# Degree rows by a crossbar transfer of fp16 columns instead of selector matmuls

## What was changed

The selector, its two matmuls a turn and the ScalarE operation that evicted their result go away. In their place ScalarE writes the scaled degrees (by 2048/64) and their "no edge" indicators as fp16 columns into `drow_n`, two operations on 128x16 elements, right after the first tile of the second norm; GpSimd has set the constant columns once. SyncE then issues one crossbar transpose of 128x512 fp16 at the head of each turn, for the next turn, ahead of the other transfers. `drow` and `rank` become fp16, so that the rank matmuls are fp16. The scale of Wself is now bounded by the rank rows too, which adds one ScalarE and one VectorE operation at the start; three small VectorE operations at the start become one less pair.

```diff
-        rank = sb("rank", [P, D], F32R)
+        rank = sb("rank", [P, D], F16)
...
-        sel = sb("sel", [P, 2, P], F16)
+        drow_n = sb("drow_n", [P, TILES, P], F16)
...
-        drow = sb("drow", [P, 2, W], F32R)
+        drow = sb("drow", [P, 2, W], F16)
...
+            def transpose_degrees(t):
+                sp.wait_ge(s_drow_n, t.count(2, 2))
+                sp.dma_start_transpose(out=drow[:, t.par].rearrange("p (t w) -> p t w", t=TILES),
+                                       in_=drow_n[:].rearrange("p t w -> p (t w)")).then_inc(drow_in, 16)
+
             def turn(t):
                 more2 = not is_last(t, 2)
+                if not is_last(t, 1):
+                    transpose_degrees(t.plus(1))
                 sp.wait_ge(v_h2_lo, t.count(4, 2))
...
             transpose(hTp, hn[:, 1], slice(0, TILES), hT_in)
+            transpose_degrees(Turn(0, 0))
...
-            def copy_drow(t):
-                act.wait_ge(drow_full, t.count(1, 1))
-                nc.scalar.activation(drow[:, t.par], ps(B_DROW), ACT.Relu, bias=row_bias[:],
-                                     scale=row_scale[:]).then_inc(s_drow, 1)
+            def degree_columns(t):
+
+                act.wait_ge(v_adj, t.count(4, 1))
+                wait(act, drow_in, t.count(16, 0))
+                degrees = deg[:].rearrange("p k t -> p t k").unsqueeze(2).broadcast_to([P, TILES, 2, 2])
+                columns = drow_n[:].rearrange("p t (a b) -> p t a b", b=LO)[:, :, 0:2]
+                nc.scalar.activation(columns[:, :, :, 0:2], degrees, ACT.Copy, scale=H_SCALE / ROW_SCALE).then_inc(s_drow_n, 1)
+                nc.scalar.activation(columns[:, :, :, 2:4], degrees, ACT.Relu, bias=one_edge[:],
+                                     scale=-H_SCALE / ROW_SCALE).then_inc(s_drow_n, 1)
...
                 norm1(t, 0)
+                if more:
+                    degree_columns(n)
...
-                if more:
-                    copy_drow(n)
...
-            copy_drow(first)
...
+            act.wait_ge(mx_zeros, 1)
+            nc.scalar.activation(rows_b[0:64], rows_bank, ACT.Abs, scale=ROW_SCALE,
+                                 accum_out=mx[0:64, 2, 3:4]).then_inc(s_wsum, 1)
...
+            act.wait_ge(drow_zeros, 3)
+            degree_columns(first)
             exp_scores(first)
...
-            def drow_job(t):
-                pe.wait_ge(s_adjb, t.count(1, 1))
-                group(ps(B_DROW), [(sel[:, k], adj_b[:, t.par, :, k * P:(k + 1) * P])
-                                   for k in range(2)]).then_inc(drow_full, 1)
-
...
                     t_job(n, 2)
-                    drow_job(n)
                     att_job(n)
...
-                pe.wait_ge(s_drow, t.count(1, 1))
-                if more:
-                    pe.wait_ge(s_drow, n.count(1, 1))
+                pe.wait_ge(drow_in, t.count(16, 16))
+                if more:
                     pe.wait_ge(v_a, n.count(2, 1))
```

More of the change, by code:

```diff
@@ L31 @@
 F32 = mybir.dt.float32
-F32R = mybir.dt.float32r
 F16 = mybir.dt.float16
@@ L48 @@
 H_SCALE = 2048.0
+ROW_SCALE = 64.0
 F_SCALE = 1024.0
@@ L62 @@
 B_X1 = (0, 1, 2, 3)
-B_DROW, B_ATT = 1, 2
+B_ATT = 2
 B_AGG = (4, 5, 6, 7)
@@ L191, in build @@
         rdeg_h = sb("rdeg_h", [P, 2, 2, TILES])
-        sel = sb("sel", [P, 2, P], F16)
+        drow_n = sb("drow_n", [P, TILES, P], F16)
         row_neg = sb("row_neg", [P, 1])
-        row_one = sb("row_one", [P, 1])
         row_scale = sb("row_scale", [P, 1])
-        row_bias = sb("row_bias", [P, 1])
-        drow = sb("drow", [P, 2, W], F32R)
+        one_edge = sb("one_edge", [P, 1])
+        drow = sb("drow", [P, 2, W], F16)
         a = sb("a", [P, 2 * TILES, N])
@@ L233, in build @@
         ident_ready, consts_ready, zeros_ready = sem("ident_ready"), sem("consts_ready"), sem("zeros_ready")
-        rank_zeros, sel_ready = sem("rank_zeros"), sem("sel_ready")
+        rank_zeros, drow_zeros = sem("rank_zeros"), sem("drow_zeros")
         mx_zeros, ones_ready = sem("mx_zeros"), sem("ones_ready")
@@ L251, in build @@
         x1_full = sem("x1_full")
-        drow_full = sem("drow_full")
+        drow_in = sem("drow_in")
         att_full = sem("att_full")
@@ L265, in build @@
         s_adjb = sem("s_adjb")
-        s_drow = sem("s_drow")
+        s_drow_n = sem("s_drow_n")
         s_agg_hi = sem("s_agg_hi")
@@ L472, in rest_of_constants @@
             def rest_of_constants():
-                nc.gpsimd.memset(rank[:].bitcast(F32), 0.0).then_inc(rank_zeros, 1)
+                nc.gpsimd.memset(rank[:], 0.0).then_inc(rank_zeros, 1)
                 nc.gpsimd.memset(An[:], 0.0).then_inc(consts_ready, 1)
[L475 to L479, removed]
+                nc.gpsimd.memset(one_edge[:], H_SCALE / ROW_SCALE).then_inc(drow_zeros, 1)
+                nc.gpsimd.memset(drow_n[:], 0.0).then_inc(drow_zeros, 1)
+                pool.wait_ge(drow_zeros, 2)
+                nc.gpsimd.memset(drow_n[:].rearrange("p t (a b) -> p t a b", b=LO)[:, :, 0:2, 4:7],
+                                 H_SCALE / ROW_SCALE).then_inc(drow_zeros, 1)
             def rstd_of(t, ready, signal, ln, part):
@@ L653, in turn @@
                 if isinstance(t.it, int) and t.index == 0:
-                    act.wait_ge(v_scale[2], 4)
+                    act.wait_ge(v_scale[2], 5)
                     for k, name in enumerate(("WadjT", "WrevT", "WselfT")):
@@ L703, in _ @@
             copy_tT(first, 0)
-            act.wait_ge(v_cols, 4)
-            copy_drow(first)
             second = Turn(0, 1)
@@ L951, in scales_w1 @@
                 at_least_tiny(2)
+                nc.vector.tensor_tensor(mall[:, 2, 2:3], mall[:, 2, 2:3], mall[:, 2, 3:4], ALU.max).then_inc(v_scale[2], 1)
+                dve.wait_ge(v_scale[2], 2)
                 nc.vector.tensor_scalar(bound[:, 2:5], mall[:, 2, 0:3], W_TOP, None, ALU.mult).then_inc(v_scale[2], 1)
-                powers(2, 2, slice(2, 5))
+                powers(2, 3, slice(2, 5))
             def down_scales():
-                dve.wait_ge(v_scale[2], 4)
+                dve.wait_ge(v_scale[2], 5)
                 nc.vector.tensor_scalar(down[:, 2:5], pow2[:, 2:5], 1.0 / H_SCALE, None, ALU.mult).then_inc(v_scale[2], 1)
-                nc.vector.tensor_scalar(hup[:], up[:, 4:5], H_SCALE, None, ALU.mult).then_inc(v_scale[2], 1)
-                dve.wait_ge(v_scale[2], 6)
+                nc.vector.tensor_scalar(hup[:], up[:, 4:5], ROW_SCALE, None, ALU.mult).then_inc(v_scale[2], 1)
+                dve.wait_ge(v_scale[2], 7)
             def rank_rows():
@@ L967, in rank_rows @@
                 dve.wait_ge(v_rank, 1)
-                nc.vector.tensor_tensor(rank[LO:64], rows[LO:64], rank[LO:64].bitcast(F32),
+                nc.vector.tensor_tensor(rank[LO:64], rows[LO:64], rank[LO:64],
                                         ALU.subtract).then_inc(v_rank, 1)
@@ L1039, in _ @@
             nc.vector.tensor_reduce(row_neg[:], blocks[:, 0:2, 2:4], AX.XY, ALU.add).then_inc(v_cols, 1)
-            nc.vector.tensor_reduce(row_one[:], blocks[:, 0:2, 4:7], AX.XY, ALU.add).then_inc(v_cols, 1)
-            dve.wait_ge(v_cols, 2)
-            nc.vector.tensor_tensor(row_bias[:], row_neg[:], row_one[:], ALU.add).then_inc(v_cols, 1)
+            dve.wait_ge(v_cols, 1)
             nc.vector.tensor_scalar(row_scale[:], row_neg[:], -2.0, 1.0, ALU.mult, ALU.add).then_inc(v_cols, 1)
@@ L1333, in _ @@
             t_job(first, 0)
-            pe.wait_ge(sel_ready, 2)
-            drow_job(first)
             pe.wait_ge(v_tb, 1)
@@ L1352, in _ @@
             nc.tensor.matmul(bias_bank, ones[:], b34[:], start=False, stop=True).then_inc(bias_full, 1)
-            pe.wait_ge(s_drow, 1)
             pe.wait_ge(v_scale[1], 1)
             fT_job(first)
-            pe.wait_ge(s_wsum, 3)
+            pe.wait_ge(s_wsum, 4)
             pe.wait_ge(v_W34_lo, 3)
```

## What the kernel has to compute

```python
adj = heads.astype(hs.dtype)
radj = jnp.swapaxes(adj, 1, 2)
deg = adj.sum(-1)
rdeg = radj.sum(-1)
deg_c = jnp.where(deg > 0, deg, 1.0)
rdeg_c = jnp.where(rdeg > 0, rdeg, 1.0)
ctx = jnp.matmul(adj, hs @ Wadj.T + badj) / deg_c[..., None]
ctx = ctx + jnp.matmul(radj, hs @ Wrev.T + brev) / rdeg_c[..., None]
ctx = ctx + hs @ Wself.T + bself
agg = jnp.einsum('bij,bijr->bir', adj, E[rels])
rel = agg @ Wr.T + br * deg[..., None]
...
rel = rel + ragg @ Wrr.T + brr * rdeg[..., None]
```

## Where the time went without the edit

| what | before |
|---|---|
| median of 3 runs | 751.69 us (751.37 to 753.66) |
| the profiled execution: its time, its span | 751.13 us, 749.3 us |
| TensorE matmul busy | 730.5 us (97%) |
| VectorE, ScalarE, GpSimd busy | 593.0, 362.0, 235.3 us (79%, 48%, 31%) |
| granted TensorE clock | 0.995 of full speed |
| share of TensorE in the chain that ended last | 93% |
| start of one 128x384 fp16 matmul to the next in a steady group | 0.16 us |
| selector matmuls, 128x512, busy | 9.5 us, x32 |
| rank matmuls, 128x384, busy | 24.3 us, x64, mean 421 ns |
| longest TensorE idle by releaser | 4.4 us on the splits L906, 3.1 us on the splits L900, 2.5 us at the start |

### Its profile

How to read it: one execution, slowest core, us unless ns; L and a number is a source line. 1 busy time by engine, 2 the same in 40 slices (tenths; PEclk the granted TensorE clock), 3 DMA queues, 4 the chain that set the end, 5 groups by cost and what they waited for, 6 DMA issues and landing times.

```text
span 749.3 us, 16105 instructions
## 1 busy us (share of the span) xinstructions
PE 730.5 (97%) x6461; PEld 456.1 (61%) x6461; DVE 593.0 (79%) x1490; ACT 362.0 (48%) x634; POOL 235.3 (31%) x270
## 2 busy tenths in 40 slices
PE   8988999999999999999999999999999999999888
PEld 6555656666665666666566666656666665666544
DVE  5898888788788878878887887888788778868654
ACT  5766273553627355362735536273553627334230
POOL 2441523324252332425233232523333251321210
PEclk9999999999999999999999999999999999999999
DMA  9613515253351625435152533515244450603121
GB/s 317 202 43 79 133 28 122 65 107 106 77 131 27 127 64 101 113 75 131 28 128 65 104 109 71 132 28 131 66 102 111 73 129 27 129 27 45 43 43 43
DMA packets 123804, 68.95 MB, mean 92 GB/s; under 512 B 99408, under 2 KB 120400, under 8 KB 123728
## 3 DMA queue, kind: packets, MB, share of 16 engines
q1 hardware_dynamic: 123728, 67.91, 37.6%
HBM read 30.93 MB, written 12.58 MB: 58 GB/s over the span
## 4 chain that ended last, share of the span: by engine, by line
PE 93%; DVE 5%; issue 1%; ACT 1%; POOL 0%; POOLq 0%; DVEq 0%
PE bank L1105 65%; PE bank L1179 13%; PE bank L1202 4%; PE bank L1144 3%; PE bank L1217 3%; PE bank L1172 2%; PE bank L1152 1%; PE bank L1155 1%; DVE yz_lo L900 1%; PE bank L1318 1%; PE bank L1314 1%; DVE x L796 0%; DVE st L799 0%; DVE yz_lo L906 0%; POOL rstd L483 0%
## 5 line engine op out<-in xcount | busy, mean ns | idle before, releaser
L483 POOL TENSOR_TENSOR rstd<-ve,minus_half 128x1 f32<-128x1 f32 (+1 forms) x80 | 63.9, 799 | 285.1 <-DVE ve L804 163.9
L1179 PE MATMUL bank<-WselfT_hi,h2Tp 128*128 128x384 f16 x384 | 102.0, 327 | 0.0
L503 POOL TENSOR_TENSOR x<-xin,bias 128x384 f32<-128x384 f32 x64 | 62.0, 1001 | 114.3 <-DVE Fn L862 101.2
L1105 PE MATMUL bank<-hTp,G_hi 128*128 128x512 f16 x288 | 87.3, 385 | 1.1 <-DVE hTp L755 1.1
L494 POOL TENSOR_TENSOR hn<-h,hn 128x384 f16<-128x384 f32 x60 | 53.0, 913 | 80.4 <-DVE a L828 80.4
L906 DVE SCALAR_TENSOR_TENSOR yz_lo<-bank,yz_hi 128x256 f16<-128x256 f32 (+1 forms) x128 | 63.4, 550 | 18.1 <-ACT yz_hi L670 18.1
L670 ACT ACTIVATE yz_hi<-bank 128x256 f16<-128x256 f32 (+1 forms) x128 | 51.9, 487 | 48.3 <-PE bank L1217 48.3
L647 ACT ACTIVATE yz_hi<-bank 128x512 f16<-128x512 f32 x96 | 48.7, 613 | 48.3 <-PE bank L1202 48.3
L607 ACT ACTIVATE h2n<-x,nmr,rstd 128x384 f16<-128x384 f32 x64 | 45.5, 710 | 53.6 <-DVE nmr L809 52.7
L900 DVE SCALAR_TENSOR_TENSOR yz_lo<-bank,yz_hi 128x512 f16<-128x512 f32 x96 | 58.9, 683 | 11.8 <-ACT yz_hi L647 11.8
L1105 PE MATMUL bank<-WadjT_hi,yz_hi 128*128 128x384 f16 x192 | 63.3, 330 | 4.4 <-DVE yz_lo L906 4.4
(11 more groups left out here) (176 smaller groups left out, 1625.7 us busy)
## 6 DMA issues: line engine op xcount, KB each, us to landing
xin<-in_x SPq DMA_DIRECT2D x16, 768.0 KB, 5.0
out<-x SPq DMA_DIRECT2D x64, 192.0 KB, 2.1
adj_l<-in_adj_lay SPq DMA_DIRECT2D x32, 256.0 KB, 4.1
adj_n<-in_adj_nat SPq DMA_DIRECT2D x32, 128.0 KB, 2.3
w1s<-in_w SPq DMA_DIRECT2D x3, 576.0 KB, 11.6
x<-in_w SPq DMA_DIRECT2D x3, 384.0 KB, 5.1
h2n<-in_w SPq DMA_DIRECT2D x1, 576.0 KB, 7.2
yz_lo<-in_w SPq DMA_DIRECT2D x1, 576.0 KB, 8.0
```

The lines of the kernel that those rows point to most:

```text
L483: nc.gpsimd.tensor_tensor(rstd[:, ln, part], ve[:, ln, part], minus_half[:, part], ALU.pow).then_inc(signal, 1)
L503: nc.gpsimd.tensor_tensor(x1[:, t.par, i], xin[:, t.par, i], bias0[:], ALU.add).then_inc(g_xb, 1)
L1105: last = nc.tensor.matmul(to, lhsT, rhs, start=(k == 0), stop=(k == len(products) - 1))
L1179: last = nc.tensor.matmul(ps(B_SELF[i], D), lhsT, rhs, start=False, stop=(k == len(g) - 1))
```

## Measured

Change in run time: -0.86%.

The changed kernel takes 745.98 us (median of 7 runs, 742.19 to 747.22) against 751.72 us of the kernel before on the same chip (median of 7, 750.98 to 753.78). The ratio is 0.9914, with a 95% interval of 0.9893 to 0.9935: 0.9% faster. Taken from the 751.69 us of the first measurement, the ratio gives 745.2 us. The profiled execution took 746.23 us, its span is 744.4 us against 749.3 before.

What follows compares the result with a forecast made beforehand. The prediction took TensorE to bound the kernel: 751.7 us less 11.9 (selector 6.5, rank matmuls 5.4) plus 1.5 (waits 1, start 0.5) gave 741.3 us, range 738.3 to 745.5.

Steps and rivals of the forecast that it cites:

- gives 1.5 us back: Whole run: 1 us taken off for waits met narrowly, plus 0.5 us for a later start on ScalarE.
- The selector term: TensorE's stream, each turn: removing the selector pair saves 0.43 us (0.53 less about 0.1 that stays), 6.5 us in all.
- waits that were met by a narrow margin: Scores and first adjacency job: tT copy and splits ready only 0.1 to 0.2 us ahead; 1 us taken off.
- The rank term: Rank matmuls in TensorE's stream: fp16 instead of fp32 saves 0.34 us a turn, 5.4 us in 16.
- the two that stand alone in a turn: Two rank matmuls outside the pair: fp16 saves about 0.1 us each, their fp32 weights loading slowly behind fp16 work.
- The pair: Two adjacent rank matmuls: 0.47 us falls to 0.33 us in fp16, 0.07 us saved each.
- the cost of the start on ScalarE: Start: ScalarE has about 1 us more before the first exponential, reaching TensorE in part, 0.5 us back.
- The rival: New transfer delays the h2 transpose for the self product: over 0.8 us waiting a turn, near 757 us; slower given 0.03.

## Looking back

### Why the prediction was right on the side and too large in size

The prediction was that TensorE bounds the kernel, that the change takes 11.9 us out of TensorE's stream and gives 1.5 us back, for 741.3 us with a range of 738.3 to 745.5. Measured were 745.98 us, or 745.2 us by the ratio to the kernel before (0.9914, 0.9893 to 0.9935, which is 743.6 to 746.8 us). That 745.2 lies inside the range by 0.3 us is in part luck: two of the misses below, the first turn and the clock in the last, had no term in the sum, and the range was not made for them.

**The main cause holds.** The kernel got faster because TensorE, busy for 97% of the span both before and after, has less to stream. Each of the 14 steady turns fell from 43.77 to 43.18 us, 0.59 us, 8.2 us in all. With only the rank matmuls in fp16 and the selector kept, the turn took 43.57 us. So 0.20 us of the 0.59 are the fp16 matmuls, and the other 0.39 us the two selector matmuls.

**The selector term was nearly right.** It was put at 0.43 us a turn, with up to 1 us in all taken off for waits that were met by a narrow margin. The matmuls brought 0.39: 0.09 us of switching to fp32 operands moved to the job before, as expected, and the scores became 0.05 us longer (1.55 to 1.60 us), which is probably that margin used up.

**The rank term was mis-sized.** It was put at 0.34 us a turn, 5.4 us in all, and measured 0.20 us, about 3 us. The step that failed is "the two that stand alone in a turn should give somewhat more, about 0.1 us each, as their fp32 weights load slowly behind fp16 work". The pair gave 0.14 us as forecast (0.47 to 0.33 us). The single ones gave 0.02 us each. For the one in the fp16 stream it took 0.34 us before and 0.32 after from the matmul ahead of it to the one behind it. Its weight load of 190 ns (98 in fp16) ran while the matmul ahead of it streamed. The load time itself fits a rule of the Trainium skill, "TensorE: Matmul & The Clock Gate", section "Weight-path perf modes — Fast Weight Load (FWL) and DoubleRow": the faster load is on for 128 weights of a dtype other than FP32. The trace agrees, 98 against 190 ns, and shows too that a faster load shortens the stream by next to nothing where another matmul covers it.

**The first turn was missed.** It became 0.80 us longer, where 0.77 us less was in the sum. The prediction put the cost of the start on ScalarE, about 1 us before the first exponential. That delay came (the exponential starts at 33.97 us, not 33.09), but TensorE began the first turn no later than before (43.61 us against 43.82). What cost time was left out of the sum: one VectorE operation that takes a maximum over one element a partition. It ran while GpSimd was adding, took 0.76 us and delayed the chain of scales, and TensorE waited 1.9 us for the split of W3 instead of 0.8. With that operation alone moved to a place where GpSimd was idle, it took 0.16 us, the wait was 0.7 us, the first turn 47.32 us instead of 48.52, and the kernel 743.76 us. Behind that wait the first turn gained only 0.30 us (40.70 to 40.40), as its other waits for VectorE stayed, at 0.8 to 1.1 us each. The Trainium skill, "SBUF — State Buffer", section "SBUF: two separate sides", has VectorE and GpSimd share a pair of ports under an exclusive lock that is held for the whole instruction, an operation with two SBUF inputs among those that need it while GpSimd reads SBUF. The trace agrees: the maximum has two inputs in SBUF, GpSimd's additions read SBUF, and it took 0.76 us beside them and 0.16 us without.

**The last turn was missed, and it is the largest step.** It took 47.72 us instead of 45.03, where 0.34 us less was in the sum. The work in it did not grow; the granted TensorE clock stood at 1.2 GHz for 10.2 us of it, after idle times of 3.06 and 3.35 us, where it did so for 3.4 us before, with the same idle times. TensorE had these idle times in the kernel before already; the sum had no term for the clock behind them. With matmuls whose results nobody reads put in those idle times, the clock stayed at 2.4 GHz, the last turn took 43.56 us and the changed kernel 741.80 us. The same filler in the kernel before gave 749.10 us and a last turn of 43.72 us. With the clock at its upper level in the last turn of both, the change is worth 7.3 us by these medians, 0.990, and 7.6 us by the spans of the profiled runs (747.6 and 740.0 us). Of the 2.8 us that these 7.6 fall short of the predicted 10.4, the 14 steady turns are 1.6 us (8.2 us, where 10.8 less 1 us for waits stood in the sum), the start and the first turn 1.0 us (0.8 us lost, where 0.3 us of gain stood there), and the last turn 0.2 us.

Why the clock stayed low for longer in the changed kernel is open. A kernel with the selector kept and only the rank matmuls in fp16 had a last turn of 47.97 us in one execution, at the same mean clock of 0.89, so the loss is no property of the whole change. Over whole executions the mean clock was 0.989 to 0.991 in six of seven of the changed kernel, and 0.993 to 0.995 in 13 of 14 of the kernel before. The Trainium skill, "TensorE: Matmul & The Clock Gate", section "What's actually happening", describes a gate that sets the clock by how busy the engine has recently been, with the lower level as the default. The runs agree: busy stretches were at 1.00, and filling the idle ones removed the fall to 0.50. An idle time alone does not tell whether the clock falls: after the 3.06 us it was at 1.00 in the kernel before and at 0.51 in the changed one.

**The rival did not come.** The strongest way to a slower kernel was the new transfer holding up SyncE's queue or the crossbar, with over 0.8 us of waiting a turn. The transfer takes 1.19 us to issue and lands 2.4 us after it, 1.8 us before SyncE issues the next one, and the h2 transposes land in 4.3 us where they took 4.2. No TensorE wait in the trace ends on it. One wait is listed without a cause, 0.8 us ahead of the first rank matmuls at 74.97 us; it ends 0.1 us after a VectorE operation for which TensorE waited 1.0 us at the same place before, and the transfer of that turn was issued at 34.56 us. The price of 757 us that was put on this rival takes about 1 us a turn: 0.8 us in each of 16 turns on top of 741.3 gives 754 us.

### What to carry to other kernels

Where one engine is busy for 97% of the span, price a change by the distance between the starts of its neighbours in that engine's stream, with and without the work: a slow weight load behind another matmul can already be hidden. Then look at the first and last pass through the loop by themselves, since the idle times that a steady pass fills come back there, and a lower TensorE clock can follow them. A one-element operation in a chain that starts the loop costs what its engine waits for, not what it computes.

### What the runs showed of the hardware that was not expected

- The granted clock differs from run to run of one kernel, and the time goes with it. The six runs of the changed kernel at a mean clock of 0.989 to 0.991 took 745.71 to 747.22 us, the one at 0.998 took 742.19 us. Of 14 runs of the kernel before, the one at 0.989 took 754.21 us and the 13 at 0.993 to 0.995 took 750.97 to 752.03 us.
- Adding 26 matmuls of 512 columns in idle stretches made the changed kernel 4.2 us faster (745.98 to 741.80 us) and the kernel before 2.6 us faster (751.73 to 749.10 us).
- Three VectorE operations on one to three elements a partition took 0.68 to 1.08 us each beside GpSimd additions; such operations took 0.15 to 0.2 us otherwise. Not every one is slowed: a copy from PSUM of four elements (0.15 us, at 43.31) and, in the kernel with the maximum moved, a reciprocal of three (0.18 us, at 44.92) ran beside the same additions at full speed.
- A crossbar transpose of 128x512 fp16 kept SyncE's queue for 1.19 us and landed in 2.4 us; the transposes of 128x1536 landed in 4.2 to 4.3 us.
